# Graph attention over an 8192 x 8192 adjacency: a new order of bit packing on TensorE and of signing and copying on ScalarE, two comparisons instead of three for ScalarE in every second supertile, and a prior in place of the no-edge branch

### Which function is being tuned?

```python
h = jnp.maximum(_layernorm(x, axis=-1), 0.0)
Wh = h @ W
e = (Wh @ a_src)[:, None] + (Wh @ a_dst)[None, :]
e = jnp.where(e > 0, e, 0.2 * e)
scores = jnp.where(adj > 0, e, -9e15)
attention = jax.nn.softmax(scores, axis=1)      # a row without edges: uniform
out = x + jax.nn.elu(attention @ Wh)
```

### What was edited?

- ScalarE compares 3 places in even supertiles and 2 in odd ones; VectorE compares 13 and 14.
- In a step of ScalarE the order was copy of packed words, sign, copy of bits, sign. It becomes sign, copy of packed words, sign, copy of bits.
- In a granule of TensorE the order was sums (below zero), pack, sums (above zero), turn, denominators. It becomes sums, turn (of the half that the granule before packed), sums, pack, denominators.
- Both copies of the sums go to ScalarE (they were one on VectorE, one on ScalarE), and add a tiny prior to numerators and denominators with the bias operand. A row without edges then yields the mean by itself, and `no_edge`, `end_mean` and their four kinds of VectorE operations go. Four small operations, one of them on GpSimd in two steps, make the prior once at the start.
- The first-half copies keep their place near the end of a block, the second-half copies move from the first step of the next block to the last step of the block, and VectorE's closing work on the second half moves ahead of the last seven comparisons of the next block's second supertile.
- The last granule is reordered in the same manner, with its last sums split in two around the denominator's transposes.

```diff
@@ -240,10 +243,14 @@
         def by_act(c):
 
 
-            return range(0, NA) if c % 2 == 0 else range(JT - NA, JT)
+            return range(0, NA) if c % 2 == 0 else range(JT - NA + 1, JT)
 
         def by_dve(c):
-            return range(NA, JT) if c % 2 == 0 else range(0, JT - NA)
+            return range(NA, JT) if c % 2 == 0 else range(0, JT - NA + 1)
+
+        def acts(n):
+
+            return n * NA - n // 2
 
         def below0(c):
@@ -464,15 +475,26 @@
                         nc.scalar.activation(below_s[:, below0(c) + t, :], s_rows[:, n], ACT.Sign,
                                              bias=sd[:, 1, j:j + 1]).then_inc(below_act, 1)
 
+
+
+                def copy_acc(k, h, part):
+                    nc.scalar.activation(acc_sb[:, k, h * HB + part.start:h * HB + part.stop],
+                                         acc[k][h][:, part], ACT.Identity, bias=prior_n[:, 0:1])\
+                        .then_inc(acc_copied, 1)
+
+                def copy_den(h):
+                    nc.scalar.activation(den_sb[:, bass.ts(h, HB)], den[h][:, :], ACT.Identity,
+                                         bias=prior_d[:, 0:1]).then_inc(acc_copied, 1)
+
                 def copy_sums(b, h):
                     act.wait_ge(granule_done, b * GR + (GR - 1 + h))
-                    nc.scalar.activation(acc_sb[:, 0, bass.ts(h, HB)], acc[0][h][:, :], ACT.Copy)\
-                        .then_inc(acc_act, 1)
-                    nc.scalar.activation(den_sb[:, bass.ts(h, HB)], den[h][:, :], ACT.Copy)\
-                        .then_inc(acc_act, 1)
+                    act.wait_ge(prior_ready, 2)
+                    copy_acc(1, h, slice(0, HB))
+                    copy_acc(0, h, slice(0, HB))
+                    copy_den(h)
 
                 def exp_end(b):
-                    act.wait_ge(num_ready, b + 1)
+                    act.wait_ge(num_ready, b * 2 + 2)
                     nc.scalar.activation(elu, num, ACT.Relu, scale=-1.0).then_inc(elu_act, 1)
                     act.wait_ge(elu_act, b + 1)
@@ -481,15 +503,11 @@
 
                     c, h = i // 2, i % 2
                     places = list(by_act((c + 1) % NC))
-                    places = places[:2] if h == 0 else places[2:]
+                    places = places[:len(places) - 1] if h == 0 else places[len(places) - 1:]
                     if c + 1 < NC:
                         compare(b, c + 1, n, places)
                     elif not last:
                         compare(b + 1, 0, 1 - n, places)
-                    if i == 0 and not first:
-                        copy_sums(b - 1, 1)
-                    if i == GR - 1:
-                        copy_sums(b, 0)
                     if i == 3 and not first:
                         exp_end(b - 1)
                     if first and h == 0 and c + 1 < XG:
@@ -498,14 +516,16 @@
                     signing = b * GR + (i + LEAD + 1)
                     pc, pq = (i + LEAD) // 2, (i + LEAD) % 2
                     sgc, sgq = (i + LEAD + 1) // 2, (i + LEAD + 1) % 2
-                    if within(packing):
-                        copy_pack(packing, pq)
                     if within(signing):
                         sign(b, sgc, 2 * sgq)
                     if within(packing):
-                        copy_bits(packing, pc % 2, pq)
+                        copy_pack(packing, pq)
+                    if i >= GR - 2 and not (last and i == GR - 1):
+                        copy_sums(b, i - (GR - 2))
                     if within(signing):
                         sign(b, sgc, 2 * sgq + 1)
+                    if within(packing):
+                        copy_bits(packing, pc % 2, pq)
 
                 sign(0, 0, 3)
                 halves_hi(0)
@@ -521,18 +541,17 @@
                 for b in range(NB):
                     for i in range(GR):
                         step(b, b % 2, i, first=(b == 0), last=(b == NB - 1))
-                last = NB - 1
+                act.wait_ge(last_neg, 1)
+                copy_acc(1, 1, slice(0, HB))
                 act.wait_ge(last_den, 1)
-                nc.scalar.activation(den_sb[:, bass.ts(1, HB)], den[1][:, :], ACT.Copy).then_inc(acc_act, 1)
+                copy_den(1)
                 for h in range(2):
                     if h == 1:
                         act.wait_ge(last_pos, 1)
                         for u in range(2):
-                            part = bass.ts(u, HB // 2)
-                            nc.scalar.activation(acc_sb[:, 0, bass.ts(2 + u, HB // 2)], acc[0][1][:, part], ACT.Copy)\
-                                .then_inc(acc_act, 1)
+                            copy_acc(0, 1, slice(u * HB // 2, (u + 1) * HB // 2))
                     tiles = bass.ts(h, HT)
-                    act.wait_ge(num_ready, NB + h)
+                    act.wait_ge(num_ready, (NB - 1) * 2 + h + 1)
                     nc.scalar.activation(elu[:, tiles, :], num[:, tiles, :], ACT.Relu, scale=-1.0)\
                         .then_inc(elu_act, 1)
...
@@ -681,8 +700,8 @@
                         j = tile_of(c, t)
                         ins = nc.vector.tensor_scalar(below8[:, below0(c) + t, :], s_rows[:, n],
                                                       neg_d[:, j:j + 1], 120.0, ALU.is_le, ALU.mult)
-                        if t == by_dve(c)[7] and sums_of is not None:
-                            copy_sums(sums_of, 0)
+                        if t == by_dve(c)[6] and ended is not None:
+                            end_half(ended, 1)
                     ins.then_inc(below_dve, 1)
 
...
@@ -737,37 +752,26 @@
                 def end_half(b, h):
                     def tie(ins, k):
                         ins.then_inc(end_c, 1)
-                        v.wait_ge(end_c, b * LINKS + h * 7 + k)
+                        v.wait_ge(end_c, b * LINKS + h * 4 + k)
 
                     tiles = bass.ds(b * RT + h * HT, HT)
                     v.wait_ge(round_pe, b * 2 + h + 1)
                     tie(den_weighed(h, tiles), 1)
                     tie(den_total(), 2)
-                    tie(nc.vector.tensor_scalar(no_edge[:, h, :], den_row[:, :], 0.0, None, ALU.is_equal), 3)
-                    tie(nc.vector.tensor_tensor(den_row[:, :], den_row[:, :], no_edge[:, h, :], ALU.add), 4)
-                    tie(nc.vector.reciprocal(recip[:, :], den_row[:, :]), 5)
+                    tie(nc.vector.reciprocal(recip[:, :], den_row[:, :]), 3)
...
-                                                ALU.mult), 6)
+                                                ALU.mult), 4)
                     nc.vector.tensor_tensor(ends, acc[0][h][:, :].rearrange("p (t k f) -> p t k f", t=HT, k=2),
                                             factors[:, :, :].unsqueeze(3).to_broadcast([P, HT, 2, F]),
                                             ALU.mult).then_inc(round_read, 1)
                     v.wait_ge(round_read, b * 2 + h + 1)
...
-                    tie(nc.vector.tensor_tensor(num[:, bass.ts(h, HT), :], ends[:, :, 0, :], ends[:, :, 1, :],
-                                                ALU.add), 7)
-
-                def end_mean(b):
-
-                    wait(v, mean_in, 1)
-                    edges = no_edge[:, :, :].rearrange("p h t -> p (h t)")
-                    nc.vector.tensor_tensor(spare, mean_wh[:, :].unsqueeze(1).to_broadcast([P, RT, F]),
-                                            over_f(edges), ALU.mult).then_inc(end_c, 1)
-                    v.wait_ge(end_c, b * LINKS + LINKS)
-                    nc.vector.tensor_tensor(num, num, spare, ALU.add).then_inc(num_ready, 1)
+                    nc.vector.tensor_tensor(num[:, bass.ts(h, HT), :], ends[:, :, 0, :], ends[:, :, 1, :],
+                                            ALU.add).then_inc(num_ready, 1)
 
                 def end_out(b):
-                    v.wait_ge(num_ready, b + 1)
+                    v.wait_ge(num_ready, b * 2 + 2)
                     nc.vector.scalar_tensor_tensor(res, num, 0.0, res, ALU.max, ALU.add).then_inc(dve_end, 1)
                     v.wait_ge(dve_end, b + 1)
...
@@ -776,17 +780,13 @@
 
                 def supertile(b, c, n, first=False):
                     ended = None if first else b - 1
-                    compare(b, c, n, sums_of=ended if c == 0 else None)
+                    compare(b, c, n, ended=ended if c == 1 else None)
                     if first:
                         low_features(c)
-                    if c == 1 and ended is not None:
-                        end_half(ended, 1)
-                        end_mean(ended)
                     unpack(b, c)
                     mask(b, c, 0)
                     if c == 0 and ended is not None:
                         end_half(ended, 0)
-                        copy_sums(ended, 1)
                     if c == 2 and ended is not None:
                         end_out(ended)
                     if first and c + 1 < XG:
@@ -812,6 +812,12 @@
                 v.wait_ge(mean_pe, 2)
```

(95 more changed lines are left out.)

8 lines of the change are left out of this document (1 added, 7 removed).

### What did one profiled run look like?

One profiled execution on the slowest core, in us unless ns is written; L12 is line 12 of the kernel. 1 busy time (PEld: TensorE's weight loads), 2 busy tenths in 40 slices (PEclk: granted clock), 3 DMA queues, 4 the chain that ended last, 5 costly groups with the idle time before them and its releaser, 6 DMA issues. The chain is left out here.

```text
span 765.2 us, 14501 instructions
## 1 busy us (share of the span) xinstructions
PE 717.8 (94%) x5828; PEld 329.1 (43%) x5828; DVE 726.9 (95%) x1282; ACT 679.0 (89%) x437; POOL 41.9 (5%) x52
## 2 busy tenths in 40 slices
PE   2667998899999999999999999999999999999996
PEld 2532433354444444454444444454444444454444
DVE  4899999899999999999999999999999999999994
ACT  2999999698999899998999899998999899998802
POOL 2200000000000001000030003000000003000100
PEclk9997999999999999999999999999999999999998
DMA  9989999899999999999999999999999999999100
GB/s 241 421 344 391 387 383 379 343 376 349 394 407 421 417 372 403 420 421 383 391 410 420 418 382 404 408 421 388 392 408 421 414 392 394 406 421 396 41 14 16
DMA packets 46868, 279.46 MB, mean 365 GB/s; under 512 B 12048, under 2 KB 12176, under 8 KB 14032
## 3 DMA queue, kind: packets, MB, share of 16 engines
q1 hardware_dynamic: 44448, 270.84, 88.9%
q0 software_dynamic: 2208, 7.60, 2.7%
q10 hardware_dynamic: 144, 0.07, 0.0%
HBM read 276.33 MB, written 2.16 MB: 364 GB/s over the span
## 5 line engine op out<-in xcount | busy, mean ns | idle before, releaser
L398 ACT ACTIVATE signs<-ring,sc 128x4096 fp8e4<-128x4096 int32 x128 | 474.7, 3709 | 0.0
L1008 PE MATMUL bank<-masks,feat 128*128 128x512 fp8e4 x2048 | 467.2, 382 | 3.3 <-issue 2.0
L1008 PEld LDWEIGHTS bank<-masks,feat 128*128 128x128 f16 x2048 | 191.4, 98 | 272.0 <-issue 61.8
L682 DVE TENSOR_SCALAR below<-rows,neg_d 128x1024 uint8<-128x1024 f32 x416 | 280.3, 750 | 4.3 <-DMA rows<-sd_rows 1.0
L709 DVE SCALAR_TENSOR_TENSOR masks<-nibbles,below 128x512 int32<-128x512 int32 x256 | 159.5, 685 | 3.6 <-ACT below L464 2.6
L715 DVE SCALAR_TENSOR_TENSOR masks<-nibbles,masks 128x512 int32<-128x512 int32 x256 | 159.3, 683 | 0.0
L1019 PE MATMUL bank<-masks,den_w 128*2 128x512 fp8e4 x2048 | 122.3, 381 | 0.0
L464 ACT ACTIVATE below<-rows,sd 128x1024 int8<-128x1024 f32 x96 | 106.6, 1148 | 7.2 <-DMA rows<-sd_rows 7.2
L933 PE MATMUL bank<-signs,weigh 128*32 128x512 fp8e4 x1024 | 68.3, 383 | 10.6 <-ACT signs L398 7.8
L405 ACT ACTIVATE packs<-bank,sc 128x512 uint16<-128x512 f32 x64 | 43.8, 684 | 28.3 <-PE bank L933 28.0
L1019 PEld LDWEIGHTS bank<-masks,den_w 128*2 128x2 f16 x2048 | 42.8, 83 | 55.2 <-issue 4.0
(11 more groups left out here) (136 smaller groups left out, 243.6 us busy)
## 6 DMA issues: line engine op xcount, KB each, us to landing
ring<-in_adj SPq DMA_DIRECT2D x128, 2048.0 KB, 12.1
rows<-sd_rows POOLq DMA_DIRECT2D x7, 512.0 KB, 10.9
feat<-in_x SPq DMA_DIRECT2D x4, 512.0 KB, 5.5
big<-in_x POOLq DMA_DIRECT2D x8, 256.0 KB, 10.3
out_x<-big POOLq DMA_DIRECT2D x7, 256.0 KB, 7.3
out_x<-big SPq DMA_DIRECT2D x2, 128.0 KB, 2.1
sd_rows<-sdT ACTq DMA_DIRECT2D x1, 64.0 KB, 7.2
w<-in_L_gnn_W SPq DMA_DIRECT2D x2, 16.0 KB, 3.0
```

The source lines that it names most:

```text
L398: nc.scalar.activation(signs_p[:, s % 2], slots[:, s], ACT.Sign, bias=minus_half, saturate=False).then_inc(signed, 1)
L682: ins = nc.vector.tensor_scalar(below8[:, below0(c) + t, :], s_rows[:, n], neg_d[:, j:j + 1], 120.0, ALU.is_le, ALU.mult)
L1008: ins = nc.tensor.matmul(acc[k][h][:, :], feats[:, k, tile_of(c, t), :], masks8[:, h, k, t, :], start=(c == 0 and t == 0), stop=(c == NC - ...
```

### How long did it take before?

| what | before |
|---|---|
| median of 3 runs | 767.48 us |
| the profiled execution: its own time, and its span | 766.86 us, 765.2 us |
| busy in the span: TensorE, VectorE, ScalarE | 717.8 us (94%), 726.9 us (95%), 679.0 us (89%) |
| granted TensorE clock, mean | 0.986 of full |
| one sign of 128x4096 on ScalarE (L398), 128 of them | 3709 ns |
| one comparison, VectorE (L682, 416) and ScalarE (L464, 96) | 750 ns, 1148 ns |
| one of the mask operations, VectorE (L709 and L715, 256 each) | 685 ns, 683 ns |
| copy of packed words, copy of bits, ScalarE (L405, L411) | 684 ns, 593 ns |
| copy of sums, 128x512, VectorE (L724) and ScalarE (L469) | 688 ns, 606 ns |

### Did it help?

The edit cost 1.5% of the run time.

The changed kernel takes 779.09 us (median of four runs, 776.89 to 780.27) against 766.69 us for the kernel before (765.5 to 768.78): a ratio of 1.0153, 95% interval 1.0136 to 1.0169. It is slower by 12 us, where 761.5 us was forecast. The profiled execution has a span of 777.5 us, the one before 765.2 us.

The account below looks back on a forecast made before the run. The prediction took TensorE to bound the middle, VectorE nearly level. From 767.5 us it took 2 (waits), 6 (order) and 0.5 (tail), and added 1.5 (first block) and 1 (coupling): 761.5 us, within 754 to 770 us.

Parts of the forecast that it names:

- TensorE bounds the middle before the change: Middle of the kernel: TensorE's groups follow one another without a wait, a granule takes 10.15 us; no matmul goes.
- VectorE gets 2.1 us less work per block: VectorE, per block of some 86 us: copies and small operations go, two comparisons of 0.7 us come, 2.1 us less.
- ScalarE's work was put at 1.1 us less per block: ScalarE: sheds two comparisons of 1.15 us and gains two copies of 0.6 us, 1.1 us less.
- A wait of 0.3 us per block goes: Beside TensorE: less VectorE and ScalarE work takes away a wait of 0.3 us per block, 2 us in all.
- The new order saves TensorE 0.1 us per granule: TensorE's granules: two changes between full-width and column-tiled matmuls, not four, save 0.1 us each, 6 us over 60 granules.
- Coupling waits give back about 1 us in all: Whole kernel: waits between coupled engines were taken to add about 1 us to the time.
- The way to a slower kernel: Bits reaching VectorE late by 0.4 us in each of 32 supertiles would give 774 us; slower was given 0.14.
- The first block and the tail: First block: two more VectorE comparisons and making the prior, 1 or 2 us more; last block's tail: 0.5 us less.

### Why was the prediction wrong?

**The main cause.** The new order lets ScalarE's signs begin only when TensorE packs, which now happens at the end of a granule. Behind a sign of 3.7 us, a copy of 0.6 us, another sign and the copy of bits, both the bits and ScalarE's comparisons reach VectorE in the last moment before the even supertiles (a block's first and third): at one such place VectorE began the masks 2.6 us ahead of TensorE's sums, hardly more than the 2.5 us of the four operations needed, where the kernel before had 4.2 us. Without a lead it then had 21.2 us of work, 14 comparisons among it, against 19.9 us of TensorE, and TensorE waited 1.3 to 1.6 us in each odd supertile. A block took 87.2 us in place of 85.9 us, and the kernel 12 us more (ratio 1.0153, 1.0136 to 1.0169). With VectorE freed from all that ScalarE delivers, the same operations took 755.5 us; with only the order of packing, signs and copies put back, 766.8 us, and there VectorE led by 5.6 us at the same place. The loss needs both halves: with the new order and ScalarE comparing three places everywhere the time was 769.1 us. How much of ScalarE's lateness comes from the place of the packing and how much from its own new order was not separated.

**TensorE bounds the middle before the change.** Right. With the old order put back and all savings on VectorE and ScalarE kept, granules ran at 10.15 us without a wait and the time was that of the kernel before (ratio 0.9994, 0.9982 to 1.0005).

**VectorE gets 2.1 us less work per block.** Right, and it shows: its busy time in a block fell from 84.7 us (423.5 us in five blocks) to 82.7 us (413.3 us in five). ScalarE's work was put at 1.1 us less per block; by the same measure it fell only from 82.0 to 81.8 us, and no run shows why. The Trainium skill (Perfetto Trace Analysis, Identifying the Most-Contended Engine) takes the occupancy of VectorE as a fair measure of how close it is to its roofline. In this trace occupancy fell from 95% to 92% while TensorE's waits for VectorE's masks rose to 22.9 us: the mean share was no measure of when the masks came.

**A wait of 0.3 us per block goes.** Right in kind, a little large in size: before the change TensorE waited 0.3 us for VectorE's closing work in three of the blocks and 0.1 us in the others; in the middle of the changed kernel it waits for masks instead.

**The new order saves TensorE 0.1 us per granule.** Right in direction, too small in size: a granule without waits fell from 10.15 to 9.93 us, twice as much, about 13 us over the 60 granules counted. The Trainium skill (TensorEngine Tiling (Array Packing), Key Properties) says that changing the tiling mode drains TensorE; the trace agrees in sign, 0.22 us less with two changes in place of four, though no run separated the drain from other effects of neighbours.

**Coupling waits give back about 1 us in all.** This is the step that failed. They gave back all 13 us and 12 more: TensorE's waits for masks alone came to 22.9 us. The 1 us was put in without a working. The prediction had found the margin itself, bits only about 1 us ahead of a stall, and took it as enough in every supertile; there was no margin, as even the third supertile, with 13 comparisons, began with a wait of 0.28 us. The prediction compared VectorE and TensorE by block, where VectorE has slack, and not by supertile, where an odd one with 14 comparisons is longer than two granules. Such a supertile needs a lead from the one before, and a lead is what late inputs forbid.

**The way to a slower kernel.** The prediction named late bits, with 774 us if they were late by 0.4 us in each supertile. That was near, but not the cause by itself: with a constant tile in place of the bits the time stayed at 779.1 us, as ScalarE's comparisons came just as late, right behind the copies. And the loss is not spread over all supertiles: it lies in the odd ones, for with ScalarE comparing three places there again the time was 769.1 us, 10 us less.

**The first block and the tail.** The first block was expected to lose 1 to 2 us and gained 0.6 us. The tail was expected to gain 0.5 us, and the end of the kernel lost: a last wait for masks of 2.47 us and a stretch behind the seventh granule of 20.6 us instead of 19.0 us. What in that stretch costs the 1.6 us was not taken apart.

### What carries over to other kernels?

When engines run level, compare their work over each stretch between two hand-overs, not over a whole period: an uneven share is harmless only while a lead can be built up, and a reordering that delivers inputs just in time takes the lead away. Before moving a producer to the end of a step, follow everything that its consumer hands on, also what merely stands behind it in the same engine's queue. To find out whether inputs are late, take all inputs from that engine away; taking one away moves the wait to the next.

### What did the runs show of the hardware?

TensorE's clock fell within an idle time of 4.11 us amid dense work. With the new order alone on the kernel before, TensorE idled that long once in a block, and the granted clock of the end of it and of the stretches behind it reads 0.50, half of the full 2.4 GHz, and later 0.79 as a mean (each line: the stretch, its length, busy us and instructions of PE, PEld, DVE, ACT and POOL, then the granted clock, the DMA share and GB/s):

```profile
266.00:268.00 2.00, 0.10 (x1) 0.14 (x2) 1.77 (x7) 1.37 (x2) 0.00 (x0) 0.50 0.99 418
268.00:270.00 2.00, 2.00 (x6) 0.63 (x5) 1.93 (x5) 0.00 (x0) 0.00 (x0) 0.50 1.00 328
270.00:272.00 2.00, 2.00 (x6) 0.74 (x5) 1.97 (x4) 0.00 (x0) 0.00 (x0) 0.50 1.01 369
272.00:274.00 2.00, 2.00 (x11) 0.72 (x13) 2.00 (x5) 0.00 (x0) 0.00 (x0) 0.79 0.99 418
```

Sixteen sums took 6.03 us there instead of 3.63 us: the wait cost 2.4 us more than itself, and about as much in six of the seven blocks that have it (1.7 us in the other). The waits of 1.3 to 1.4 us in the changed kernel had no such sequel; the window from 270 to 355 us reads a clock of 1.00. The Trainium skill (TensorE: Matmul & The Clock Gate, What's actually happening) describes the clock gate as having two levels, half and full; the readings of 0.50 and 1.00 agree.
